# A GNN and mixture-of-experts kernel: low halves formed on VectorE, and the fourth message sum moved behind the last FFN chunk

## The chip, the cores and the metric

The kernel runs on one core of one Trainium2 chip. The metric is the device time of one execution in microseconds, as the median of several.

## What is computed

10,000 nodes with 512 features, 10,000 edges sorted by destination. A graph layer and a mixture of eight small experts follow each other, each behind a layer norm and with a residual:

```python
n = layernorm(x)
mean = segment_sum(n[src], dst) / max(degree, 1)
x = x + relu(concat([n, mean]) @ w.T)            # w: 512 x 1024
m = layernorm(x)
probs = softmax(m @ Wr + br)                      # 8 experts, the best 2 kept
for e in range(8):
    out += cw[:, e] * (relu(m @ W1[e] + b1[e]) @ W2[e] + b2[e])   # 512 -> 64 -> 512
x = x + out
```

## The kernel before, in words

Nodes lie along the free dimension, in 20 blocks of 512 (the last block, taken first, is narrower), features on the 128 partitions in four chunks. The eight experts together form a hidden layer of 512. Every product is made of three matmuls: each operand is split into a rounded high half and a low half (value minus high half), and hi x hi, hi x lo and lo x hi are summed. So each matrix operand costs a copy on ScalarE (the high half) and a subtraction (the low half).

The instruction order of every engine is written by hand. Function `iteration(k, i, q)` of each engine is one **round**; three rounds are written out, then a hardware loop runs two rounds eight times, then the last rounds are written out. Within a round three blocks are in work at once: the GNN layer of block i (flag `z`), the experts of block i-1 (flag `h`), and the loading and scaling of own rows of block i+1 (`x_next`) and i+2 (`own`). The four 128-node tiles of block i+1 are summed over their edges in steps 0 to 3 (`SUMMED`), while the tile after each is given its statistics and weights (`WEIGHED`).

The order on TensorE in one round: GNN chunks 0 to 3 on the neighbour means (`gnn_chunk`, lines 970 to 972; the first waits for all four low halves of the means, `s_mtlo`), the logits transposed (line 996) between them, GNN chunk 4, the gates transposed (line 1003), message sum 0 (line 934), then GNN chunks 5 to 7 on the own rows with gate spreading (line 1011) and hidden chunks (lines 1017 to 1020) between them, message sums 1 and 2, the first three chunks of the second expert layer (`ffn_chunk`, lines 1032 to 1037), message sum 3, the fourth chunk, and the router product (`route`, lines 987 to 990; it waits for the four low halves of x1 and that of the squares). Each message sum adds one-hot matmuls into the one PSUM bank `m_ps`.

A message passes four engines: GpSimd gathers the rows (line 541); VectorE takes statistics (lines 1238, 1242), one-hot and weight (1248, 1251, 1254), and after ScalarE's first guess of the rsqrt (721, 723) makes scale and shift with three Newton steps and two products (1259 to 1268); ScalarE applies them twice, as f32 and as f16 high half (727, 732); GpSimd subtracts (568, `message_lo`); TensorE sums. ScalarE then copies the high half of the mean (762) and VectorE the low half (1316).

GpSimd also scales the own rows (`own_scale`, line 609) and forms three low halves: of the own rows (`own_lo`, line 613, tile `xs_lo`), of the gated first expert layer (`hidden_lo`, line 617, tile `hd_lo`) and of x1, the output of the graph layer (`x1_low`, line 622, tile `x1_lo`, shown as x_lo), four of each in a round. VectorE makes the gating product (1427), x1 (1421), the sum of squares (1433, 1439), its low half (1443), the rsqrt of the own rows (1119 to 1126), the routing (1332 to 1414) and the output (1448). SyncE issues the loads: a chunk of own rows (line 405) is loaded when the low half two chunks before it has been taken, since two buffers (`xst`) alternate. The products of a hidden chunk leave two buffers (`hid`) in the same way: a copy of spread gates waits for the low half two before it.

Of the kernel before, what the change touches and what calls it, by code (L numbers as in the profile page):

```python
# [28 lines left out]
def moe_gnn_kernel(nc, x, xt, edges, dst, w_gnn, w_router, b_router, w1, b1, w2, b2, out):  # L29
# [25 lines left out]
    with ctx:  # L55
# [429 lines left out]
        def _(pool):  # L485
# [125 lines left out]
            def own_lo(k, i, c, n):  # L611
                pool.wait_ge(s_xshi, num(k, i, 4, c + 1))
                pool.tensor_tensor(xs_lo[:, c, 0:n], xst[:, c % 2, 0:n], f32(xs_hi[:, c, 0:n]), op=ALU.subtract).then_inc(s_xslo, 1)  # L613

            def hidden_lo(k, i, c, n):
                pool.wait_ge(s_hhi, num(k, i, 4, c + 1))
                pool.tensor_tensor(hd_lo[:, c, 0:n], hid[:, c % 2, 0:n], f32(hd_hi[:, c, 0:n]),  # L617
                                   op=ALU.subtract).then_inc(s_hlo, 1)

            def x1_low(k, i, c, n):  # L620
                pool.wait_ge(s_x1hi, num(k, i, 4, c + 1))
                pool.tensor_tensor(x1_lo[:, c, 0:n], ring[:, i % 2, c, 0:n], f32(x1_hi[:, c, 0:n]),
                                   op=ALU.subtract).then_inc(s_x1lo, 1)

# [13 lines left out]
            def iteration(k, i, q):  # L638
                z, h, x_next = live(q, 0), live(q, -1), live(q, 1)
                n_x = width(q, 1)  # L640
# [3 lines left out]
                if x_next:  # L644
                    for c in range(2):
                        own_scale(k, i + 1, c, n_x)
                    for c in range(2):
                        own_lo(k, i + 1, c, n_x)
                edges(k, i, 1, q)
                if h:  # L650
                    hidden_lo(k, i - 1, 0, width(q, -1))
                if x_next:
                    for c in range(2, 4):
                        own_scale(k, i + 1, c, n_x)
                if h:
                    hidden_lo(k, i - 1, 1, width(q, -1))
                edges(k, i, 2, q)
                if h:
                    hidden_lo(k, i - 1, 2, width(q, -1))
                if x_next:  # L660
                    for c in range(2, 4):
                        own_lo(k, i + 1, c, n_x)
                if q is not None and q == -1:
                    weight_lo(2 * KC, 4 * KC)
                if h:
                    hidden_lo(k, i - 1, 3, width(q, -1))
                if z:
                    for c in range(KC):
                        x1_low(k, i, c, width(q, 0))
# [5 lines left out]
        def _(act):  # L675
# [147 lines left out]
            def iteration(k, i, q):  # L823
# [66 lines left out]
                guess_of(k, i, 3, q)  # L890
                mean_of(k, i, 3, q)
                messages_of(k, i, 3, q)
# [5 lines left out]
        def _(pe):  # L898
# [145 lines left out]
            def iteration(k, i, q):  # L1044
# [41 lines left out]
                sums(3)  # L1086
                if h:
                    ffn_chunk(k, i - 1, KC - 1, n_h, z)
                if z:
                    if q is not None and q == 0:  # L1090
                        pe.wait_ge(s_wrc, 6)
                    route(k, i, n_z)
# [5 lines left out]
        def _(dve):  # L1098
# [341 lines left out]

            def squares_lo(k, i, n):
# [8 lines left out]
            def iteration(k, i, q):  # L1450
                z, h, own = live(q, 0), live(q, -1), live(q, 2)
                n_z, n_h = width(q, 0), width(q, -1)
# [26 lines left out]
                if own:  # L1479
                    own_stat(k, i + 2, 0)  # L1480
                    own_stat(k, i + 2, 1)

# [3 lines left out]
                if own:  # L1486
                    own_stat(k, i + 2, 2)
                    own_stat(k, i + 2, 3)
# [8 lines left out]
                if summed[1]:  # L1497
                    mean_lo(k, i, 1)
                if own:
# [9 lines left out]
                if z:  # L1509
                    squares_first(k, i, n_z)  # L1510
                    squares_rest(k, i, n_z)
                if summed[2]:
# [9 lines left out]
                if weighed[2]:  # L1522
                    first_scale(k, i, 2)
                if z:
                    squares_lo(k, i, n_z)
# [52 lines left out]
```

## Time and profile before

| what | value |
|---|---|
| median of 3 runs | 1572.11 us |
| lowest and highest | 1569.99, 1574.06 us |
| the profiled execution | 1572.62 us |
| its span, first to last instruction | 1571.0 us |
| TensorE clock granted, mean | 0.856 of full speed |
| busy share: TensorE, VectorE, ScalarE, GpSimd | 75%, 65%, 34%, 48% |
| DMA | 145.42 MB, mean 93 GB/s |

A busy share tells how long an engine had an instruction in it, not whether it got on: an instruction that is held up by another engine counts as busy. PE is TensorE, DVE VectorE, ACT ScalarE, POOL GpSimd, SP SyncE. A name with q behind it is the engine's sequencer.

### The profile page before, as it was taken

What the parts mean: (1) busy time and instruction counts of PE and PEld (TensorE: products, weight loads), DVE (VectorE), ACT (ScalarE), POOL (GpSimd) and SP (SyncE); (2) the same over time, 40 slices, a digit from 0 to 9 for tenths busy, and PEclk for the clock granted to TensorE, in tenths of its full rate; (3) what the DMA queues carried; (4) which work ended last, traced back from release to release, by engine and by line L of the source; (5) the groups of instructions that cost most, each with busy time, mean ns of one, the idle gap of its engine ahead of it and who ended that gap; (6) DMA issues with size and microseconds to landing.
All of it is one profiled execution on the core that took longest, in us unless ns stands there. A gap on an engine that the chain in (4) does not pass through costs nothing.

```text
span 1571.0 us, 24667 instructions
## 1 busy us (share of the span) xinstructions
PE 1185.7 (75%) x5482; PEld 922.0 (59%) x5483; DVE 1022.3 (65%) x2628; ACT 530.7 (34%) x1028; POOL 756.5 (48%) x665
## 2 busy tenths in 40 slices
PE   2323868979797797979779797886969695646697
PEld 2223756757576575757657576665747574434575
DVE  7576767676675766667576676768586868436532
ACT  1134324332333324234342433433342434235121
POOL 4465446354544644454464544545454555345321
PEclk7556989989898898989889898988979798867798
DMA  2444232423423252442325243241414141311100
GB/s 81 130 123 136 72 107 67 142 71 119 121 76 114 62 153 64 115 129 67 124 53 153 79 114 116 66 139 37 152 29 149 43 147 28 120 54 39 57 27 27
DMA packets 101909, 145.42 MB, mean 93 GB/s; under 512 B 34725, under 2 KB 46581, under 8 KB 101680
## 3 DMA queue, kind: packets, MB, share of 16 engines
q1 hardware_dynamic: 86616, 97.12, 20.8%
q0 software_dynamic: 14336, 46.17, 10.7%
q14 instruction: 207, 1.70, 0.4%
q8 instruction: 22, 0.36, 0.1%
q10 hardware_dynamic: 728, 0.08, 0.0%
HBM read 122.75 MB, written 20.64 MB: 91 GB/s over the span
## 4 chain that ended last, share of the span: by engine, by line
PE 39%; issue 22%; DVE 21%; ACT 8%; POOL 4%; DVEq 3%; DMA 3%; ACTq 1%; POOLq 0%; SPq 0%
PE yz_ps L970 7%; PE yz_ps L971 7%; PE yz_ps L972 7%; PE r_ps L987 2%; PE yz_ps L1035 2%; PE m_ps L934 2%; DVE ring L1421 2%; PE yz_ps L1036 2%; PE yz_ps L1037 2%; DVE stat L1113 2%; POOL halves L568 2%; ACT x_hi L800 2%; DMA x_in<-in_x 2%; ACT halves L732 2%; DVEq L364 2%
## 5 line engine op out<-in xcount | busy, mean ns | idle before, releaser
L934 PE MATMUL m_ps<-onehot,halves 128*128 128x128 f16 x936 | 90.4, 257 | 297.6 <-POOL halves L568 297.4
L934 PEld LDWEIGHTS m_ps<-onehot,halves 128*128 128x128 f16 x936 | 69.4, 115 | 324.4 <-POOL halves L568 313.5
L568 POOL TENSOR_TENSOR halves<-arena,halves 128x512 f16<-128x512 f32 x117 | 135.7, 1161 | 226.5 <-ACT halves L732 184.2
L541 POOL DMA_INDIRECT arena<-in_x,edge x160 | 164.8, 1030 | 114.7 <-DMA edge<-edge_list 71.2
L617 POOL TENSOR_TENSOR hd_lo<-arena,hd_hi 128x512 fp32r<-128x512 f32 (+1 forms) x80 | 101.8, 1273 | 209.0 <-ACT hd_hi L789 208.4
L613 POOL TENSOR_TENSOR xs_lo<-arena,xs_hi 128x512 fp32r<-128x512 f32 (+1 forms) x80 | 106.6, 1353 | 158.8 <-ACT xs_hi L784 158.8
L727 ACT ACTIVATE arena<-arena,shift,scale 128x512 f32<-128x512 f32 x117 | 95.0, 812 | 192.8 <-DVE shift L1268 183.9
L1035 PE MATMUL yz_ps<-hd_hi,w_hi 128*128 128x512 f32 (+1 forms) x320 | 143.6, 449 | 0.0
L1036 PE MATMUL yz_ps<-hd_hi,w_lo 128*128 128x512 f32 (+1 forms) x320 | 139.5, 436 | 0.0
L1037 PE MATMUL yz_ps<-hd_lo,w_hi 128*128 128x512 f32 (+1 forms) x320 | 137.5, 430 | 0.0
L1019 PE MATMUL h_ps<-x_hi,w_lo 128*128 128x512 f32 (+1 forms) x320 | 135.8, 425 | 0.0
L1018 PE MATMUL h_ps<-x_lo,w_hi 128*128 128x512 f32 (+1 forms) x320 | 135.2, 422 | 0.0
L1017 PE MATMUL h_ps<-x_hi,w_hi 128*128 128x512 f32 (+1 forms) x320 | 134.7, 421 | 0.0
L1238 DVE TENSOR_SCALAR rel<-edge,rdeg 128x2 f32<-128x2 int32 x80 | 79.1, 989 | 84.1 <-issue 80.2
L970 PE MATMUL yz_ps<-xs_hi,wg_hi 128*128 128x512 f32 (+1 forms) x320 | 130.5, 408 | 0.0
L970 PE MATMUL yz_ps<-mt_hi,wg_hi 128*128 128x512 f32 (+1 forms) x320 | 128.7, 402 | 1.7 <-DVE mt_lo L1316 1.7
L1242 DVE BATCH_NORM_STATS2 stat_e<-arena 128x6 f32<-128x512 f32 x176 | 112.7, 679 | 25.1 <-DMA arena<-in_x,edge_further 15.3
L972 PE MATMUL yz_ps<-xs_hi,wg_lo 128*128 128x512 f32 (+1 forms) x320 | 126.6, 396 | 0.0
L971 PE MATMUL yz_ps<-xs_lo,wg_hi 128*128 128x512 f32 (+1 forms) x320 | 126.5, 395 | 0.0
L971 PE MATMUL yz_ps<-mt_lo,wg_hi 128*128 128x512 f32 (+1 forms) x320 | 126.2, 394 | 0.0
L972 PE MATMUL yz_ps<-mt_hi,wg_lo 128*128 128x512 f32 (+1 forms) x320 | 126.0, 394 | 0.0
L1254 DVE SCALAR_TENSOR_TENSOR weighted<-onehot,rdeg 128x128 f32<-128x128 f16 x176 | 120.1, 717 | 0.0
(191 smaller groups left out, 2611.2 us busy)
## 6 DMA issues: line engine op xcount, KB each, us to landing
x_in<-in_x SPq DMA_DIRECT2D x76, 256.0 KB
arena<-in_xt SPq DMA_DIRECT2D x76, 256.0 KB, 4.3
ring<-in_xt SPq DMA_DIRECT2D x19, 1024.0 KB, 8.2
out<-ring SPq DMA_DIRECT2D x76, 256.0 KB, 2.1
rdeg<-deg_rows SPq DMA_DIRECT2D x80, 64.5 KB, 3.3
rstd_b<-rstd_rows SPq DMA_DIRECT2D x20, 256.0 KB, 4.3
arena<-in_x,edge POOLq DMA_INDIRECT x160, 4.1
ring<-in_w_gnn SPq DMA_DIRECT2D x2, 1024.0 KB, 8.8
```

Source lines behind the costliest of these rows:

```text
L541: pool.indirect_dma_start(out=raw[:, slot, a, :], out_offset=None, in_=x[:, :], in_offset=bass.IndirectOffsetOnAxis(ap=edges[:, a, 0:1], a ...
L568: pool.tensor_tensor(msg_lo[:, a, :], msg[:, a, :], msg_hi[:, a, :], op=ALU.subtract).then_inc(s_mlo, 1)
L934: last = nc.tensor.matmul(m_ps[:, c * P:(c + 1) * P], part[:, a, c * P:(c + 1) * P], onehot[:, place + a, :], start=first and c == 0 and p ...
L970: nc.tensor.matmul(yz[oc][:, 0:n], wg_hi[:, kc, f], hi[:, c, 0:n], start=step == 0, stop=False)
L971: nc.tensor.matmul(yz[oc][:, 0:n], wg_hi[:, kc, f], lo[:, c, 0:n], start=False, stop=False)
L972: last = nc.tensor.matmul(yz[oc][:, 0:n], wg_lo[:, kc, f], hi[:, c, 0:n], start=False, stop=step == 2 * KC - 1)
L1017: nc.tensor.matmul(hb[hc % 2][:, 0:n], w1_hi[:, c, f], x1_hi[:, c, 0:n], start=c == 0, stop=False)
L1018: nc.tensor.matmul(hb[hc % 2][:, 0:n], w1_hi[:, c, f], x1_lo[:, c, 0:n], start=False, stop=False)
L1019: nc.tensor.matmul(hb[hc % 2][:, 0:n], w1_lo[:, c, f], x1_hi[:, c, 0:n], start=False, stop=False)
L1035: nc.tensor.matmul(yz[oc][:, 0:n], w2_hi[:, kc, f], hd_hi[:, kc, 0:n], start=False, stop=False)
L1036: nc.tensor.matmul(yz[oc][:, 0:n], w2_lo[:, kc, f], hd_hi[:, kc, 0:n], start=False, stop=False)
L1037: last = nc.tensor.matmul(yz[oc][:, 0:n], w2_hi[:, kc, f], hd_lo[:, kc, 0:n], start=False, stop=kc == KC - 1)
```

## The change

GpSimd's `own_lo`, `hidden_lo` and `x1_low` are removed and the same three functions are written for VectorE, with the same semaphores. Their places in VectorE's order are written by hand. On TensorE message sum 3 moves behind the fourth chunk of the second expert layer. On ScalarE the messages of step 3 go ahead of the mean of step 3, and on VectorE the output rows go ahead of the low half of that mean.

```diff
 gpsimd
-            def own_lo(k, i, c, n):
-                pool.wait_ge(s_xshi, num(k, i, 4, c + 1))
-                pool.tensor_tensor(xs_lo[:, c, 0:n], xst[:, c % 2, 0:n], f32(xs_hi[:, c, 0:n]), op=ALU.subtract).then_inc(s_xslo, 1)
...
                 edges(k, i, 0, q)
-                if x_next:
-                    for c in range(2):
-                        own_scale(k, i + 1, c, n_x)
-                    for c in range(2):
-                        own_lo(k, i + 1, c, n_x)
+                if live(q, 1):
+                    own_scale(k, i + 1, 0, width(q, 1))
+                    own_scale(k, i + 1, 1, width(q, 1))
                 edges(k, i, 1, q)
-                if h:
-                    hidden_lo(k, i - 1, 0, width(q, -1))
-                if x_next:
-                    for c in range(2, 4):
-                        own_scale(k, i + 1, c, n_x)
-                if h:
-                    hidden_lo(k, i - 1, 1, width(q, -1))
+                if live(q, 1):
+                    own_scale(k, i + 1, 2, width(q, 1))
+                    own_scale(k, i + 1, 3, width(q, 1))
                 edges(k, i, 2, q)
-                if h:
-                    hidden_lo(k, i - 1, 2, width(q, -1))
-                if x_next:
-                    for c in range(2, 4):
-                        own_lo(k, i + 1, c, n_x)
...
-                if h:
-                    hidden_lo(k, i - 1, 3, width(q, -1))
-                if z:
-                    for c in range(KC):
-                        x1_low(k, i, c, width(q, 0))
                 edges(k, i, 3, q)
 scalar
                 guess_of(k, i, 3, q)
+                messages_of(k, i, 3, q)
                 mean_of(k, i, 3, q)
-                messages_of(k, i, 3, q)
 tensor
+                if h:
+                    ffn_chunk(k, i - 1, KC - 1, n_h, z)
                 sums(3)
-                if h:
-                    ffn_chunk(k, i - 1, KC - 1, n_h, z)
 vector
+            def x1_low(k, i, c, n):
+                dve.wait_ge(s_x1hi, num(k, i, 4, c + 1))
+                dve.tensor_tensor(x1_lo[:, c, 0:n], ring[:, i % 2, c, 0:n], f32(x1_hi[:, c, 0:n]), op=ALU.subtract).then_inc(s_x1lo, 1)
...
                     own_stat(k, i + 2, 1)
+                if x_next:
+                    own_lo(k, i + 1, 0, n_x)
+                    own_lo(k, i + 1, 1, n_x)
                 if h:
                     gated(k, i - 1, 0, n_h)
                 if own:
                     own_stat(k, i + 2, 2)
+                if h:
+                    hidden_lo(k, i - 1, 0, n_h)
+                if own:
                     own_stat(k, i + 2, 3)
...
                     mean_lo(k, i, 1)
+                if h:
+                    hidden_lo(k, i - 1, 1, n_h)
                 if own:
                     own_rstd(k, i + 2)
...
                     squares_first(k, i, n_z)
+                if h:
+                    hidden_lo(k, i - 1, 2, n_h)
+                if z:
                     squares_rest(k, i, n_z)
+                if x_next:
+                    own_lo(k, i + 1, 2, n_x)
+                    own_lo(k, i + 1, 3, n_x)
...
                     first_scale(k, i, 2)
+                if h:
+                    hidden_lo(k, i - 1, 3, n_h)
                 if z:
+                    for c in range(KC):
+                        x1_low(k, i, c, n_z)
                     squares_lo(k, i, n_z)
...
                     first_scale(k, i, 3)
+                if h:
+                    out_rows(k, i - 1, n_h)
                 if summed[3]:
                     mean_lo(k, i, 3)
-                if h:
-                    out_rows(k, i - 1, n_h)
```

## Rows read from the trace of the kernel before

**Rows 1.** the page, busy time by engine (us, share of the span, instructions).

```profile
PE 1185.7 (75%) x5482; PEld 922.0 (59%) x5483; DVE 1022.3 (65%) x2628; ACT 530.7 (34%) x1028; POOL 756.5 (48%) x665
```

**Rows 2.** the waits (us in total, times, longest us).

```profile
PE m_ps L934 <- POOL halves L568: 297.4, 49, 22.2
```

**Rows 3.** busy time by stretch (length, busy us of each engine, clock, DMA).

```profile
154.87:218.19 63.32, 46.30 (x255) 38.69 (x254) 44.51 (x122) 22.28 (x48) 32.55 (x29) 0.86 0.27 73
218.19:1032.90 814.71, 685.25 (x3066) 530.25 (x3064) 550.37 (x1464) 282.08 (x556) 404.96 (x338) 0.90 0.35 102
1032.90:1339.93 307.03, 246.65 (x1153) 191.65 (x1152) 221.10 (x504) 118.86 (x220) 153.72 (x132) 0.88 0.31 92
1339.93:1479.78 139.85, 79.41 (x400) 60.97 (x398) 73.03 (x207) 50.75 (x90) 68.23 (x62) 0.72 0.20 59
```

**Rows 4.** groups by line: busy us, mean ns; idle before them.

```profile
L617 POOL TENSOR_TENSOR hd_lo<-arena,hd_hi 128x512 fp32r<-128x512 f32 (+1 forms) x80 | 101.8, 1273 | 209.0 <-ACT hd_hi L789 208.4
...
L613 POOL TENSOR_TENSOR xs_lo<-arena,xs_hi 128x512 fp32r<-128x512 f32 (+1 forms) x80 | 106.6, 1353 | 158.8 <-ACT xs_hi L784 158.8
...
L622 POOL TENSOR_TENSOR x_lo<-ring,x_hi 128x512 fp32r<-128x512 f32 (+1 forms) x80 | 97.6, 1249 | 0.2 <-ACT x_hi L800 0.2
```

**Rows 5.** timeline of TensorE in one round (start us, us).

```profile
799.62 0.50 PE L1011 MATMUL r_ps<-rows,spread 128*128 128x512 f32 x1 [2.37 <-ACT arena L795]
...
814.17 0.39 PE L1037 MATMUL yz_ps<-hd_lo,w_hi 128*128 128x512 f32 x1
...
822.92 1.03 PE L934 MATMUL m_ps<-onehot,halves 128*128 128x128 f16 x8 [8.36 <-POOL halves L568]
...
824.71 0.63 PE L1037 MATMUL yz_ps<-hd_lo,w_hi 128*128 128x512 f32 x1
...
831.03 0.39 PE L970 MATMUL yz_ps<-mt_hi,wg_hi 128*128 128x512 f32 x1
```

**Rows 6.** timeline of VectorE in the same round.

```profile
788.71 4.37 DVE L1238 TENSOR_SCALAR rel<-edge,rdeg 128x2 f32<-128x2 int32 x1 [1.49 <-issue]
...
801.80 2.48 DVE L1421 SCALAR_TENSOR_TENSOR ring<-yz_ps,ring 128x512 f32<-128x512 f32 x4
...
807.11 2.39 DVE L1439 TENSOR_TENSOR sqs<-sqs,arena 128x512 f32<-128x512 f32 x2 [1.63 <-ACT arena L805]
...
811.78 0.67 DVE L1427 SCALAR_TENSOR_TENSOR arena<-h_ps,arena 128x512 f32<-128x512 f32 x1
...
816.13 0.88 DVE L1259 SCALAR_TENSOR_TENSOR newton<-guess 128x2 f32<-128x2 f32 x1 [1.80 <-ACT guess L723]
...
825.13 0.68 DVE L1316 SCALAR_TENSOR_TENSOR mt_lo<-m_ps,mt_hi 128x512 fp32r<-128x512 f32 x1
```

**Rows 7.** timeline of GpSimd in the same round.

```profile
790.52 2.52 POOL L609 TENSOR_TENSOR arena<-arena,rstd_b 128x512 f32<-128x512 f32 x2
...
814.50 4.93 POOL L622 TENSOR_TENSOR x_lo<-ring,x_hi 128x512 fp32r<-128x512 f32 x4
```

**Rows 8.** timeline of VectorE in a heavy round.

```profile
1084.40 10.62 DVE L1254 SCALAR_TENSOR_TENSOR weighted<-onehot,rdeg 128x128 f32<-128x128 f16 x1
...
1101.98 0.68 DVE L1316 SCALAR_TENSOR_TENSOR mt_lo<-m_ps,mt_hi 128x512 fp32r<-128x512 f32 x1
```

**Rows 9.** timeline of GpSimd in the same heavy round.

```profile
1089.84 5.03 POOL L622 TENSOR_TENSOR x_lo<-ring,x_hi 128x512 fp32r<-128x512 f32 x4
```

**Rows 10.** durations of two lines (ns: least/median/most).

```profile
L1254 DVE SCALAR_TENSOR_TENSOR weighted<-onehot,rdeg x176: 247/280/10617, 58.2 to 1466.3; 128x128 f32<-128x128 f16 x176
...
L1119 DVE SCALAR_TENSOR_TENSOR newton_s<-guess_s x20: 154/1246/1255, 23.8 to 1301.9; 128x4 f32<-128x4 f32 x20
```

**Rows 11.** timeline of SyncE in the light round.

```profile
785.17 1.02 SPq L405 DMA_DIRECT2D arena<-in_xt  x2
```

**Rows 12.** DMA issues (KB each, median us to landing).

```profile
arena<-in_xt SPq DMA_DIRECT2D x76, 256.0 KB, 4.3
```

**Rows 13.** timeline of TensorE at the end of the heavy round.

```profile
1107.74 0.40 PE L970 MATMUL yz_ps<-mt_hi,wg_hi 128*128 128x512 f32 x1
```

More of the change, by code:

```diff
@@ L609, in own_scale @@
                 pool.tensor_tensor(xst[:, c % 2, 0:n], xst[:, c % 2, 0:n], rstd_b[:, 0:n], op=ALU.mult).then_inc(s_xs, 1)
-            def own_lo(k, i, c, n):
-                pool.wait_ge(s_xshi, num(k, i, 4, c + 1))
-                pool.tensor_tensor(xs_lo[:, c, 0:n], xst[:, c % 2, 0:n], f32(xs_hi[:, c, 0:n]), op=ALU.subtract).then_inc(s_xslo, 1)
[L615 to L623, printed above, removed]
             pool.wait_ge(s_pre, 22)
@@ L638, in iteration @@
             def iteration(k, i, q):
-                z, h, x_next = live(q, 0), live(q, -1), live(q, 1)
-                n_x = width(q, 1)
                 if q is not None and q == -1:
@@ L1085, in iteration @@
                         ffn_chunk(k, i - 1, kc, n_h, z)
-                sums(3)
                 if h:
                     ffn_chunk(k, i - 1, KC - 1, n_h, z)
+                sums(3)
                 if z:
@@ L1439, in squares_rest, with own_lo, hidden_lo @@
                     dve.tensor_tensor(sqs[:, 0:n], sqs[:, 0:n], sqa[:, a, 0:n], op=ALU.add).then_inc(s_sqs, 1)
+            def own_lo(k, i, c, n):
+                dve.wait_ge(s_xshi, num(k, i, 4, c + 1))
+                dve.tensor_tensor(xs_lo[:, c, 0:n], xst[:, c % 2, 0:n], f32(xs_hi[:, c, 0:n]), op=ALU.subtract).then_inc(s_xslo, 1)
+            def hidden_lo(k, i, c, n):
+                dve.wait_ge(s_hhi, num(k, i, 4, c + 1))
+                dve.tensor_tensor(hd_lo[:, c, 0:n], hid[:, c % 2, 0:n], f32(hd_hi[:, c, 0:n]), op=ALU.subtract).then_inc(s_hlo, 1)
+            def x1_low(k, i, c, n):
+                dve.wait_ge(s_x1hi, num(k, i, 4, c + 1))
+                dve.tensor_tensor(x1_lo[:, c, 0:n], ring[:, i % 2, c, 0:n], f32(x1_hi[:, c, 0:n]), op=ALU.subtract).then_inc(s_x1lo, 1)
             def squares_lo(k, i, n):
@@ L1450, in iteration @@
             def iteration(k, i, q):
-                z, h, own = live(q, 0), live(q, -1), live(q, 2)
-                n_z, n_h = width(q, 0), width(q, -1)
+                z, h, own, x_next = live(q, 0), live(q, -1), live(q, 2), live(q, 1)
+                n_z, n_h, n_x = width(q, 0), width(q, -1), width(q, 1)
                 summed = [tile_live(q, j, SUMMED) for j in range(4)]
```

## The prediction

> **What bounds the kernel now.** I read the page's engine totals first: VectorE is busy for 65% of the span, GpSimd for 48% [rows 1]. Neither is full, so the question is who waits for whom. The list of waits gives one large answer on TensorE: 297.4 us in 49 waits for GpSimd's split of a message tile [rows 2]. That is 19% of the span; it is where a gain has to come from.
>
> Next I cut the span into rounds, each ended by the last router matmul. The twelve rounds from 218.19 to 1032.90 take 814.71 us, 67.9 each; I call them light. The four up to 1339.93 take 76.8 each and have more message items (heavy). One round with many items takes 139.85 [rows 3]. A light round of 63.32 ahead of them makes it thirteen light ones. In each round GpSimd forms twelve low halves, in three groups of 80 over the kernel [rows 4].
>
> In one light round, 762.57 to 830.80, TensorE's timeline shows two holes: 2.37 us ahead of the fourth gate spreading, and 8.36 us ahead of the fourth message sum, at 822.92. The third chunk of the second layer had started its last matmul at 814.17. The fourth chunk stands behind that sum and runs with a duration of 0.63 a matmul where 0.39 is usual, so TensorE pays again after the hole: it is at the 1.2 GHz level there, at 2.4 before. The next round's first GNN chunk starts at 831.03 [rows 5].
>
> Who holds up the sum? The scale for its messages comes from VectorE, and VectorE's own rows are odd: a two-element operation takes 4.37 us at 788.71, two adds 2.39 where four reads of the same width take 2.48, the first small Newton step 0.88 [rows 6]. GpSimd was in a two-input operation each time: the four x1 differences fill 814.50 to 819.43, the scaling pair 790.52 to 793.04 [rows 7]. The 4.37 us end with that pair. So GpSimd's low halves hold VectorE up, VectorE is late with the scale, ScalarE and GpSimd with the message, and TensorE waits. In a heavy round it is worse: a one-hot weighting stands for 10.62 us, till the end of GpSimd's string, whose last four operations end at 1094.87 [rows 8, 9]; the median of its kind is 0.28. The first of the two own-rstd steps has a median of 1.25 and a least of 0.15 [rows 10].
>
> The Trainium skill, "SBUF — State Buffer", section "Who interferes with whom", says that VectorE with two SBUF inputs and GpSimd reading SBUF exclude each other for the whole instruction. By that, one VectorE instruction should wait for one GpSimd instruction, some 1.3 us; the trace shows waits through whole strings. With single waits only, the heavy rounds below would gain nothing from the broken string, and the sum would be about 28 us higher, near 1552.
>
> **What leaves GpSimd.** The three groups: 106.6, 101.8 and 97.6 us, 306 in all, twelve instructions a round of some 1.3 us. GpSimd keeps scaling, message splits and gathers. It issues them earlier, since none is queued behind a low half that waits for ScalarE; the SyncE loads of own-row chunks 2 and 3 need the first two own low halves, which come at the same time as before, 785.
>
> **What VectorE gets.** Twelve two-input operations a round. Four of like width in a string take 2.48 us, 0.62 each [rows 6]: 7.4 us a round, if nothing blocks. They could cost 1.3 each as on GpSimd if the interface is shared badly; I take 0.62, the row of the same engine, and keep the other for the range.
>
> **The light round, step by step, in the times of the round shown.**
> (a) The own low halves 0 and 1 lie mostly in VectorE's wait for the first hidden product, but meet the message split: +0.4. The first hidden low half adds 0.6. The two-element operation would come at 789.7. The loads of chunks 2 and 3 are issued at 785.17 and land 4.3 us later [rows 11, 12], so GpSimd's scaling pair runs from 789.6 to 792.1 and VectorE is free at 792.2 instead of 793.1: -0.9.
> (b) The second hidden low half +0.6; the two own-rstd steps are no longer blocked (1.25 to 0.15 for the first; the second is taken to lose as much, a little less): -2.0.
> (c) The third hidden low half fits in the wait of 1.63 us. The pair of adds 2.39 to 1.4: -1.0. Own low halves 2 and 3: +1.2. The operation behind them is no longer blocked, -0.9, but its register loads, which ran under the blocked adds, now show: +1.1.
> So the fourth gating stands at 811.78 - 1.9 = 809.9.
> (d) Behind it come ScalarE's work and then the scale chain, 816.13 to shortly before 819.9: it needs 1.0 without the x1 differences on GpSimd, -2.7. The fourth hidden low half runs from 815.3 to 815.9. TensorE is done with three chunks by about 813.5 (the smaller hole at 799 shrinks by 0.8), waits 2.4 us, and starts the fourth chunk at 816 in place of 823.7.
> (e) VectorE: +0.6 for that low half, +2.5 for four x1 differences, +1.15 because the message split falls among them. From -4.6 this gives -0.35: the fourth tile's mean would come at 825.13 - 0.35 = 824.8. It now waits for the four output adds, which the new order puts ahead of it: +2.5, 827.3, and 0.68 for itself [rows 6].
> (f) The next round's first chunk needs that mean: 828.0, against 831.03. TensorE finishes chunk, fourth sum and router by 822 to 824, so the hole has moved to here, 4 to 6 us long. The clock was low after the hole at 822.92 [rows 5], so it may be here: 12 matmuls at up to 0.24 more, 2.9; bounds 0 and 2.9, I take 2.0, as the new hole is shorter. VectorE's routing waits behind that chunk, so this is paid in full.
> A light round: -3.0 + 2.0 = -1.0; thirteen: -13.
>
> **Heavy rounds.** In the one shown the fourth mean starts at 1101.98 and the next chunk at 1107.74 [rows 8, 13]. Gone: 10.4 of the 10.62, 2.0 and 0.9 as above, 13.3. Added: 12 x 0.62 less 1.9 in waits, 5.5; 1.15; register loads 1.1; output adds 2.5; 10.3. The mean starts at 1099.0, the chunk at 1099.7: -8.0, with 1.0 for a clock after a shorter hole -7.0. Four: -28. The round of 139.85 us has another string of the same kind behind its low halves, so -7. In the first 155 us and the last 91 I take 0: there the same instructions are either few or beside TensorE.
>
> **The sum.** -13 - 28 - 7 = -48 on a span of 1571.0 is 1523; the profiled run itself took 1572.62, 1.6 more than its span, and 0.5 above the median of three, 1572.11. That gives 1524.
>
> **The reorder** on its own costs nothing on ScalarE: the messages of the fourth step go ahead of the mean, 1.6 us, but VectorE has four output adds to do meanwhile, 2.5 us. If VectorE were already done, the mean would be 1.6 later a round, 27 us.
>
> **Rivals.**
> A, more is gained: the clock holds through the new hole and the two-element operation gets in ahead of the scaling pair. Light rounds -3.0 - 1.0 = -4.0, thirteen -52; heavy -8.0, four -32; -8: 1480. For it: the hole is split in three. Against: after 8.36 us the clock was low.
> B, the change does not free VectorE in the heavy rounds: it is caught by another string (the scaling pair and a message split remain). Then only -13: 1572 - 13 = 1559. For it: a string ending elsewhere could hold as long. Against: with the low halves gone the longest string is 2.52 and 1.2 us.
> C, slower: VectorE becomes the bound in every round. Its new operations have two SBUF inputs and each can be caught by what GpSimd still does. I counted two clashes a round. Four more of 1.2 us are 4.8 on the chain to the fourth mean, in 17 rounds 82 us: 1524 + 82 = 1606. It decides from 2.4 further clashes a round (48 / 17 / 1.2). For it: the mean that starts the round is now the last thing VectorE does. Against: GpSimd's remaining two-input work is 9 to 10 us in 67. The page named above gives this rival its rule, that both engines share the second read interface; where the clashes fall only the rows say.
> **Chances.** The forecast 0.52, A 0.22, B 0.12, C 0.14. The likeliest is 1524. From 1475 to 1580 holds all but the tail of A and most of C, about 0.8; the forecast's own range is 1500 to 1550 (clock loss 0 to 2.9, 13 x 2 us either way). A change of 0.3%, 5 us, is about what can be told here. Faster: 0.52 less 0.02, 0.22, and 0.08 of B: 0.80. Same: 0.06. Slower: 0.14.
>
> **What the profile after would show.** GpSimd about 450 us busy, VectorE 900 to 1000; the 10.62 us weighting gone; the first own-rstd step near 0.2 in place of 1.25. On TensorE the hole at the fourth sum replaced by one of 2 to 3 us at the fourth chunk (waiting for VectorE's low half) and one of 4 to 6 at the round's first GNN chunk, waiting for the fourth mean. Light rounds near 67, heavy ones near 70. I am wrong if the first-chunk hole is over 8 us (C), or absent with rounds under 65 (A); or if small VectorE operations are still held for over 3 us.

## The result, and the profile after

The changed kernel takes 1483.18 us, median of four runs (1480.54 to 1485.43), against 1571.05 beside it: a ratio of 0.9439, interval 0.9415 to 0.9464. That is 88 us less. The forecast was 1524, with a range of 1475 to 1580: the direction and the range hold, the likeliest value was 41 us too high. Line numbers above about 640 are 32 less in the new file.

The page's busy times answer to [rows 1]:

```profile
PE 1163.2 (78%) x5482; PEld 896.8 (60%) x5483; DVE 1011.9 (68%) x2868; ACT 527.7 (36%) x1028; POOL 470.7 (32%) x425
```

GpSimd is 286 us less busy. VectorE took over 240 instructions, some 150 us at 0.62 each (an estimate), and is still 10 us less busy than before: what it paid for them, it had lost to being held. TensorE runs the same 5482 matmuls in 22.5 us less, at a mean granted clock of 0.888 in place of 0.856. The low halves are gone from GpSimd's strings, and with them the longest holds of the rounds. The weighting of the one-hot and the first own-rstd step, least/median/most in ns, answer to [rows 10]:

```profile
L1222 DVE SCALAR_TENSOR_TENSOR weighted<-onehot,rdeg x176: 248/280/3343, 58.8 to 1382.1; 128x128 f32<-128x128 f16 x176
```

```profile
L1087 DVE SCALAR_TENSOR_TENSOR newton_s<-guess_s x20: 147/150/275, 23.6 to 1240.2; 128x4 f32<-128x4 f32 x20
```

By rounds (length first, in us; the answer to [rows 3]):

```profile
156.73:216.61 59.88, 47.64 (x255) 39.77 (x253) 39.78 (x125) 20.67 (x46) 18.30 (x16) 0.86 0.24 65
216.61:993.98 777.37, 681.12 (x3066) 519.39 (x3064) 556.16 (x1609) 279.99 (x556) 229.91 (x194) 0.94 0.38 106
993.98:1268.12 274.14, 236.37 (x1154) 183.83 (x1152) 203.42 (x564) 120.35 (x225) 98.42 (x85) 0.92 0.36 106
1268.12:1393.37 125.25, 74.03 (x400) 56.51 (x398) 67.58 (x220) 50.93 (x90) 53.94 (x50) 0.77 0.26 77
```

The twelve light rounds went from 814.71 to 777.37 us (64.8 each), the one ahead of them from 63.32 to 59.88, the four heavy ones from 307.03 to 274.14, the long one from 139.85 to 125.25. In order: -37.3, -3.4, -32.9, -14.6, together -88.2. The span is 87.2 shorter (1571.0 to 1483.8); the stretch ahead of these rounds grew by 1.9 and the one after them shrank by 0.8. Of the 40 us by which the forecast of -48 fell short, 28 are in the thirteen light rounds, 5 in the heavy ones and 8 in the long one.

One light round of the changed kernel on TensorE (start us, us), the answer to [rows 5]; the round is 733.79 to 798.95:

```profile
738.29 0.79 PE L938 MATMUL yz_ps<-mt_hi,wg_hi 128*128 128x512 f32 x1 [4.10 <-DVE mt_lo L1284]
...
743.70 0.42 PE L964 MATMUL r_ps<-ident,arena 18*128 18x18 f32 x4
...
776.80 0.50 PE L979 MATMUL r_ps<-rows,spread 128*128 128x512 f32 x1 [1.57 <-ACT arena L763]
...
792.88 0.50 PE L1003 MATMUL yz_ps<-hd_hi,w_hi 128*128 128x512 f32 x1 [2.68 <-DVE hd_lo L1415]
...
795.79 0.40 PE L902 MATMUL m_ps<-onehot,halves 128*128 128x128 f16 x4
...
803.36 0.80 PE L938 MATMUL yz_ps<-mt_hi,wg_hi 128*128 128x512 f32 x1 [4.02 <-DVE mt_lo L1284]
```

The hole of 8.36 us ahead of the message sum is gone. In its place there are three: 4.10 us ahead of the round's first chunk, 1.57 ahead of the fourth gate spreading, 2.68 ahead of the fourth chunk. The first chunk takes 5.4 us to the transposes, where it took 2.9 before:

```profile
833.93 0.42 PE L996 MATMUL r_ps<-ident,arena 18*128 18x18 f32 x4
```

Its first matmul takes 0.79 us where it took 0.39 [rows 5]. After the 4.10 us hole the granted clock is 0.50, TensorE is at 1.2 GHz in place of 2.4; behind the hole of 2.68 us it is at 2.4 (length, busy us of each engine, clock, DMA):

```profile
738.30:743.70 5.40, 5.40 (x12) 3.78 (x12) 0.00 (x0) 0.00 (x0) 0.83 (x1) 0.50 0.51 144
...
792.80:795.80 3.00, 2.92 (x13) 2.19 (x13) 3.00 (x5) 1.06 (x2) 1.66 (x1) 1.00 0.01 3
```

In the kernel before, a stretch that begins 1.5 us behind its smaller hole of 2.37 us was at 1.2 GHz as well, which the prediction did not count:

```profile
801.10:804.50 3.40, 3.40 (x9) 2.30 (x7) 3.33 (x7) 1.06 (x1) 2.50 (x3) 0.50 0.30 36
```

So the length of a hole alone doesn't tell whether the clock falls behind it: 2.37 us before, it did, 2.68 after, it didn't. The waits of the whole kernel (us in total, times, longest) show the three holes again; the first line answers to [rows 2]:

```profile
PE m_ps L902 <- POOL halves L568: 153.7, 30, 20.9
...
DVE rel L1206 <- issue: 65.9, 48, 2.0
PE yz_ps L938 <- DVE mt_lo L1284: 59.7, 18, 4.1
...
PE yz_ps L1003 <- DVE hd_lo L1415: 29.9, 13, 4.8
```

And the same round on VectorE, the answer to [rows 6]:

```profile
737.47 0.68 DVE L1284 SCALAR_TENSOR_TENSOR mt_lo<-m_ps,mt_hi 128x512 fp32r<-128x512 f32 x1
744.16 0.16 DVE L1300 TENSOR_SCALAR mean<-r_ps 128x4 f32<-128x4 f32 x1 [6.01 <-PE r_ps L964]
...
767.45 2.81 DVE L1206 TENSOR_SCALAR rel<-edge,rdeg 128x2 f32<-128x2 int32 x1 [1.48 <-issue]
...
777.60 2.48 DVE L1389 SCALAR_TENSOR_TENSOR ring<-yz_ps,ring 128x512 f32<-128x512 f32 x4
...
782.90 1.42 DVE L1407 TENSOR_TENSOR sqs<-sqs,arena 128x512 f32<-128x512 f32 x2 [0.83 <-ACT arena L773]
784.24 1.28 DVE L1411 TENSOR_TENSOR xs_lo<-arena,xs_hi 128x512 fp32r<-128x512 f32 x2
785.50 0.23 DVE L1206 TENSOR_SCALAR rel<-edge,rdeg 128x2 f32<-128x2 int32 x1
...
786.83 0.67 DVE L1395 SCALAR_TENSOR_TENSOR arena<-h_ps,arena 128x512 f32<-128x512 f32 x1
...
791.18 0.16 DVE L1227 SCALAR_TENSOR_TENSOR newton<-guess 128x2 f32<-128x2 f32 x1 [1.80 <-ACT guess L691]
...
792.14 0.68 DVE L1415 TENSOR_TENSOR hd_lo<-arena,hd_hi 128x512 fp32r<-128x512 f32 x1
792.75 3.46 DVE L1419 TENSOR_TENSOR x_lo<-ring,x_hi 128x512 fp32r<-128x512 f32 x4
...
796.13 0.68 DVE L1423 TENSOR_TENSOR hd_lo<-sqs,hd_hi 128x512 fp32r<-128x512 f32 x1
796.74 0.34 DVE L1206 TENSOR_SCALAR rel<-edge,rdeg 128x2 f32<-128x2 int32 x1
...
802.63 0.68 DVE L1284 SCALAR_TENSOR_TENSOR mt_lo<-m_ps,mt_hi 128x512 fp32r<-128x512 f32 x1
809.18 0.16 DVE L1300 TENSOR_SCALAR mean<-r_ps 128x4 f32<-128x4 f32 x1 [5.88 <-PE r_ps L964]
```

Beside it the kernel before, two rows of the same engine: the first operation of step 3 with 1.05 us of idle time ahead, and the start of the routing.

```profile
821.62 0.23 DVE L1238 TENSOR_SCALAR rel<-edge,rdeg 128x2 f32<-128x2 int32 x1 [1.05 <-issue]
...
834.39 0.16 DVE L1332 TENSOR_SCALAR mean<-r_ps 128x4 f32<-128x4 f32 x1 [4.76 <-PE r_ps L996]
```

GpSimd in that round, the answer to [rows 7]: the scaling pair still holds VectorE's 767.45, and the message split falls into the four x1 differences, 3.46 us where 2.48 would do.

```profile
767.68 2.54 POOL L609 TENSOR_TENSOR arena<-arena,rstd_b 128x512 f32<-128x512 f32 x2
...
794.00 1.66 POOL L568 TENSOR_TENSOR halves<-arena,halves 128x512 f16<-128x512 f32 x1 [14.68 <-ACT halves L700]
```

Another cause of the late message would be that GpSimd's split stood in its order behind the low halves. In the round before it did not wait for them: GpSimd was idle for 2.27 us ahead of it, until ScalarE had the message ready (and for 3.70 us in the heavy round shown).

```profile
821.71 1.15 POOL L568 TENSOR_TENSOR halves<-arena,halves 128x512 f16<-128x512 f32 x1 [2.27 <-ACT arena L727]
```

### The profile page after: what moved, and what is told of

Its sections match the earlier page's. It is cut to its first block, busy times and chain, and to the rows that moved or that the text cites. A ratio compares the mean times of both kernels' runs of the same rounds, so it can differ in the third digit from the quotient of the medians.

```text
span 1483.8 us, 24595 instructions
## 1 busy us (share of the span) xinstructions
PE 1163.2 (78%) x5482; PEld 896.8 (60%) x5483; DVE 1011.9 (68%) x2868; ACT 527.7 (36%) x1028; POOL 470.7 (32%) x425
## 4 chain that ended last, share of the span: by engine, by line
DVE 29%; PE 29%; issue 20%; ACT 11%; DVEq 4%; DMA 3%; POOL 1%; ACTq 1%; POOLq 0%; SPq 0%
PE yz_ps L938 7%; PE yz_ps L939 7%; PE yz_ps L940 7%; DVE x_lo L1419 3%; DVE ring L1428 3%; ACT halves L700 2%; ACT x_hi L768 2%; DVE ring L1389 2%; DVE stat L1081 2%; DMA x_in<-in_x 2%; DVE arena L1395 2%; DVE mt_lo L1284 2%; DVEq L364 2%; ACT mt_hi L730 2%; DVE xs_lo L1411 1%
## 5 line engine op out<-in xcount | busy, mean ns | idle before, releaser
L902 PE MATMUL m_ps<-onehot,halves 128*128 128x128 f16 x936 | 80.9, 240 | 153.9 <-POOL halves L568 153.7
L938 PE MATMUL yz_ps<-mt_hi,wg_hi 128*128 128x512 f32 (+1 forms) x320 | 141.7, 443 | 59.7 <-DVE mt_lo L1284 59.7
L1003 PE MATMUL yz_ps<-hd_hi,w_hi 128*128 128x512 f32 (+1 forms) x320 | 130.0, 406 | 29.9 <-DVE hd_lo L1415 29.9
L939 PE MATMUL yz_ps<-mt_lo,wg_hi 128*128 128x512 f32 (+1 forms) x320 | 137.0, 428 | 0.0
L940 PE MATMUL yz_ps<-mt_hi,wg_lo 128*128 128x512 f32 (+1 forms) x320 | 136.5, 426 | 0.0
L1004 PE MATMUL yz_ps<-hd_hi,w_lo 128*128 128x512 f32 (+1 forms) x320 | 128.3, 401 | 0.0
L938 PEld LDWEIGHTS yz_ps<-mt_hi,wg_hi 128*128 128x128 f32 x320 | 67.3, 210 | 83.6 <-DVE mt_lo L1284 31.3
L1284 DVE SCALAR_TENSOR_TENSOR mt_lo<-m_ps,mt_hi 128x512 fp32r<-128x512 f32 x80 | 55.2, 689 | 85.1 <-ACT mt_hi L730 85.1
L689 ACT ACTIVATE ln_v<-mv,eps_col 128x2 f32<-128x2 f32 x88 | 25.6, 291 | 246.3 <-DVE mv L1219 246.3
L609 POOL TENSOR_TENSOR arena<-arena,rstd_b 128x512 f32<-128x512 f32 (+1 forms) x80 | 100.0, 1271 | 26.6 <-DMA arena<-in_xt 25.8
```

What stands on the lines that cost most here:

```text
L902: last = nc.tensor.matmul(m_ps[:, c * P:(c + 1) * P], part[:, a, c * P:(c + 1) * P], onehot[:, place + a, :], start=first and c == 0 and p ...
L938: nc.tensor.matmul(yz[oc][:, 0:n], wg_hi[:, kc, f], hi[:, c, 0:n], start=step == 0, stop=False)
L939: nc.tensor.matmul(yz[oc][:, 0:n], wg_hi[:, kc, f], lo[:, c, 0:n], start=False, stop=False)
L940: last = nc.tensor.matmul(yz[oc][:, 0:n], wg_lo[:, kc, f], hi[:, c, 0:n], start=False, stop=step == 2 * KC - 1)
L1003: nc.tensor.matmul(yz[oc][:, 0:n], w2_hi[:, kc, f], hd_hi[:, kc, 0:n], start=False, stop=False)
L1004: nc.tensor.matmul(yz[oc][:, 0:n], w2_lo[:, kc, f], hd_hi[:, kc, 0:n], start=False, stop=False)
```

## The experiments

All were timed beside the kernel before; ratios are to it, with their intervals. For comparison between them 0.001 is 1.6 us. Each computes the whole output.

**The moves alone, the reorder alone.** The moves without the reorder:

```diff
+                sums(3)
                 if h:
                     ffn_chunk(k, i - 1, KC - 1, n_h, z)
-                sums(3)
...
+                mean_of(k, i, 3, q)
                 messages_of(k, i, 3, q)
-                mean_of(k, i, 3, q)
...
+                if summed[3]:
+                    mean_lo(k, i, 3)
                 if h:
                     out_rows(k, i - 1, n_h)
-                if summed[3]:
-                    mean_lo(k, i, 3)
```

> Changed kernel, but with the old order of the fourth message sum, the messages and mean of step 3 on ScalarE, and mean and output rows on VectorE. If the gain comes from GpSimd's low halves no longer holding VectorE: TensorE waits about 5.7 us ahead of the fourth sum in place of 2.5 and 4.1 at two places, so the time stays at 1483 to 1495 us. If it comes from the reorder: 1545 us or more.

1449.33 us, ratio 0.9231 (0.9208 to 0.9254). Faster than the changed kernel by 0.021, some 33 us. Its waits:

```profile
PE m_ps L902 <- POOL halves L568: 227.6, 44, 20.9
```

One hole ahead of the sum, larger in total than in the changed kernel (227.6 against 153.7), and next to none at the first and the fourth chunk (1.7 us in one wait). The reorder moved 74 us of waits away from the sum and bought 88 elsewhere, ahead of the first and the fourth chunk. TensorE is also busy for 21 us less without it (1142.3 against 1163.2), at a granted clock of 0.897 against 0.888.

The reverse, the kernel before with only the three swaps (tensor, scalar, vector):

```diff
-                sums(3)
                 if h:
                     ffn_chunk(k, i - 1, KC - 1, n_h, z)
+                sums(3)
...
+                messages_of(k, i, 3, q)
                 mean_of(k, i, 3, q)
-                messages_of(k, i, 3, q)
...
+                if h:
+                    out_rows(k, i - 1, n_h)
                 if summed[3]:
                     mean_lo(k, i, 3)
-                if h:
-                    out_rows(k, i - 1, n_h)
```

> The kernel before with the reorder alone; the low halves stay on GpSimd. If the holds of VectorE are the cause: a light round gains at most the 2.8 us from 831.0 to 828.2 less 2.5 for a low clock, so 1535 to 1570, likeliest 1555. If the reorder is the cause: about 1490.

1537.36 us, ratio 0.9788 (0.9768 to 0.9808): 33 us faster than before: inside the expected range, and twice the 17 us of its likeliest value. The reorder gains where the low halves are on GpSimd and loses as much where they are on VectorE. The moves give 0.077 alone and 0.035 behind the reorder. So the change gains by its moves and would gain more without the reorder; the two parts don't add up.

**One of the three groups.** The four x1 low halves back to GpSimd, rest as changed:

```diff
 gpsimd
+                if live(q, 0):
+                    for c in range(KC):
+                        x1_low(k, i, c, width(q, 0))
                 edges(k, i, 3, q)
 vector
-                    for c in range(KC):
-                        x1_low(k, i, c, n_z)
                     squares_lo(k, i, n_z)
```

> Changed kernel with the four x1 low halves back on GpSimd, ahead of its fourth step. Holds as the cause: the Newton steps are held again (+2.7 us a round), VectorE saves 2.5 us of its own time, the one message split clash goes (-1.0), the heavy rounds get a string of 5 us back: 1490 to 1525, likeliest 1500. If VectorE's own time were the bound and holds did not matter: 1483 - 17 x 3.5 = 1424.

1465.87 us, ratio 0.9325 (0.9307 to 0.9343): neither expectation holds. It is 18 us faster than the changed kernel, not slower, and far from 1424. Its waits:

```profile
PE m_ps L909 <- POOL halves L568: 161.7, 30, 21.0
...
PE yz_ps L1010 <- DVE hd_lo L1422: 69.1, 13, 7.8
...
PE yz_ps L945 <- DVE mt_lo L1291: 12.4, 11, 4.0
```

The hole ahead of the fourth chunk grows from 29.9 to 69.1 us (the second Newton step of the scale chain has a mean of 366 ns again, against 167 in the changed kernel, and the fourth hidden low half is behind it), and that of the first chunk falls from 59.7 to 12.4. What stands late on VectorE decides: with 2.5 us less to do between the scale chain and the fourth mean, it gives back at the first chunk what it loses at the fourth. The prediction's own terms for this group say the same: 2.7 us gained at the scale chain against 2.5 and 1.15 paid behind it, 1 us a round for keeping it on GpSimd; the expectation of this run counted otherwise. By rounds, the thirteen light ones take 24 us less than in the changed kernel, the heavy ones 5 less, and the long one 12 more. So moving this group lengthened the light rounds of the changed kernel and shortened the long one.

Only this group moved, on the kernel before:

```diff
 gpsimd
-                if z:
-                    for c in range(KC):
-                        x1_low(k, i, c, width(q, 0))
 vector
                 if z:
+                    for c in range(KC):
+                        x1_low(k, i, c, n_z)
                     squares_lo(k, i, n_z)
```

> The kernel before with only the four x1 low halves moved to VectorE. Holds as the cause: light rounds lose the 2.7 us of held Newton steps and pay 2.5 us behind the scale, where there was slack, so -2.7 each; heavy rounds lose half of the 10.6 us string: 1525 us (1510 to 1545). If it is the number of instructions on GpSimd, a third of the gain of 88 us: 1542. If reorder: 1571.

1506.52 us, ratio 0.9593 (0.9571 to 0.9614): 64 us, more than expected. A light round is 2.8 us shorter, near the expected 2.7, a heavy one 6.6. One group of three brings over half of the moves' 121 us. On GpSimd this group ran beside the scale chain; what counts is which ones are moved, and in which order of the rest, more than how many.

**Are strings held through?** On the kernel before, low halves on GpSimd wait for the low half ahead of them, so that the string has gaps; nothing else is changed. A hidden low half right ahead of a scaling pair gets none.

```diff
 gpsimd, own_lo
+                if c % 2:
+                    pool.wait_ge(s_xslo, num(k, i, 4, c))
                 pool.wait_ge(s_xshi, num(k, i, 4, c + 1))
 gpsimd, x1_low
+                if c == 0 and (not isinstance(k, int) or i > 0):
+                    wait_apart(pool, (s_hlo, num(k, i - 1, 4, 4)))
+                elif c:
+                    pool.wait_ge(s_x1lo, num(k, i, 4, c))
                 pool.wait_ge(s_x1hi, num(k, i, 4, c + 1))
 gpsimd, iteration
+                if x_next and h:
+                    wait_apart(pool, (s_xslo, num(k, i + 1, 4, 4)))
                 if h:
                     hidden_lo(k, i - 1, 3, width(q, -1))
```

> The kernel before, with each of GpSimd's low halves waiting for the one ahead of it to be finished, so that they don't follow without a gap. If VectorE is held through a string because GpSimd's instructions follow each other directly: the 10.6 us hold falls to some 1.3, heavy rounds 5 to 8 us shorter, 1535 to 1555. If a string holds VectorE anyway, or the holds are not what costs: 1572 to 1580.

1540.34 us, ratio 0.9808 (0.9772 to 0.9844): 30 us from nothing but added waits on GpSimd, with the same work on every engine. In a heavy round the weighting gets in at the first gap. VectorE's row, then GpSimd's two around its end at 1069.40:

```profile
1066.26 3.14 DVE L1262 SCALAR_TENSOR_TENSOR weighted<-onehot,rdeg 128x128 f32<-128x128 f16 x1
```

```profile
1067.96 1.29 POOL L615 TENSOR_TENSOR xs_lo<-arena,xs_hi 128x512 fp32r<-128x512 f32 x1
1069.41 1.37 POOL L615 TENSOR_TENSOR xs_lo<-arena,xs_hi 128x512 fp32r<-128x512 f32 x1 [0.16 <-POOL xs_lo L615]
```

The hold of 10.62 us has become one of 3.14, over two operations of GpSimd, and a pause of 0.16 us ended it. All weightings, in ns, against a most of 10617 before:

```profile
L1262 DVE SCALAR_TENSOR_TENSOR weighted<-onehot,rdeg x176: 248/280/4630, 58.3 to 1429.0; 128x128 f32<-128x128 f16 x176
```

The most is now 4.63 us, at places where a hidden low half and the second scaling pair follow a gather without a gap. So VectorE can be held for more than one instruction of GpSimd when these follow each other directly. The Trainium skill ("SBUF — State Buffer", section "Who interferes with whom") describes the lock as one for the whole instruction; the measurement goes further, and it decides.

Two things of the expectation failed. The longest hold didn't fall to 1.3 us, and a heavy round is 2.8 us shorter, not 5 to 8, though its hold is some 7 us shorter; the thirteen light rounds together gave 14 us. Nor does the gain show where the prediction looked for it: TensorE waits for the message for 292.5 us in place of 297.4, and 23 of the 35 us by which the profiled span is shorter are TensorE's own busy time (1162.6 in place of 1185.7), at a granted clock of 0.868 in place of 0.856. That the gaps gain is shown; by which path is not. And 30 us is what they gain, of the 121 us of the moves: how much of the rest is holding and how much that a low half takes 0.62 us on VectorE for some 1.3 on GpSimd was not separated.

**What did the forecast miss?** Two waits ahead of VectorE's register loads of steps 2 and 3, for results that VectorE itself has just issued:

```diff
+                if x_next:
+                    wait_apart(dve, (s_xslo, num(k, i + 1, 4, 4)))
                 if summed[2]:
                     further_items(k, i, 2)
...
+                if z:
+                    wait_apart(dve, (s_sqlo, num(k, i, 1, 1)))
                 if summed[3]:
                     further_items(k, i, 3)
```

> Changed kernel with two waits added on VectorE ahead of its register loads of steps 2 and 3, for its own low halves just issued. If the register loads now run under the string of low halves, and this is what the forecast missed: they show again, +1.1 to 1.7 us at each place, 17 rounds, 1515 to 1540 us. If they were never hidden: 1483 to 1488.

1551.45 us, ratio 0.9873 (0.984 to 0.9907): 68 us slower than the changed kernel, beyond the expected range; a light round is 68.2 us, 3.4 more than in the changed kernel. The idle time ahead of the first operation of a step is there again:

```profile
816.74 1.28 DVE L1411 TENSOR_TENSOR xs_lo<-arena,xs_hi 128x512 fp32r<-128x512 f32 x2
819.79 0.23 DVE L1206 TENSOR_SCALAR rel<-edge,rdeg 128x2 f32<-128x2 int32 x1 [1.76 <-issue]
```

```profile
DVE rel L1206 <- issue: 125.4, 84, 2.1
```

It is 125.4 us in all, against 65.9 in the changed kernel and 84.6 before. Without the waits, VectorE's sequencer can load its registers while the engine still has instructions to do, and two or more low halves in front hide 1.7 us of it. A wait for the last of them takes this away, and the time grows by about what is idle (59.5 us) and a little more.

**Which part of the reorder costs?** The changed kernel with the mean first again on ScalarE and VectorE, while the sum stays behind the chunk:

```diff
+                mean_of(k, i, 3, q)
                 messages_of(k, i, 3, q)
-                mean_of(k, i, 3, q)
...
+                if summed[3]:
+                    mean_lo(k, i, 3)
                 if h:
                     out_rows(k, i - 1, n_h)
-                if summed[3]:
-                    mean_lo(k, i, 3)
```

> Changed kernel with the mean of step 3 ahead of the messages on ScalarE and ahead of the output rows on VectorE again; the message sum stays behind the fourth chunk. If the output rows ahead of the mean are what made the reorder cost 34 us: the first chunk of a round starts 2.4 us earlier, its hole of 4.1 us falls under 2, 1440 to 1455 us. If the cost lies in TensorE's own order (the wait for the fourth hidden low half): no change, 1483.

1430.02 us, ratio 0.9088 (0.9058 to 0.9118), 10 us under the expected range. With the moves alone at 0.9231 and the changed kernel at 0.9439: moving the sum gains 0.014, 22 us; setting output rows and messages ahead of the mean costs 0.035, 55 us. The waits:

```profile
PE m_ps L902 <- POOL halves L568: 153.5, 31, 20.9
...
PE yz_ps L938 <- DVE ring L1428: 24.5, 13, 2.3
```

The first chunk's wait is 24.5 us in place of 59.7, and its releaser is now the output row that frees its bank.

**Taking the first chunk off the mean.** TensorE starts the round with an own-row chunk, whose operands have long been there:

```diff
-                own = step >= KC
-                c = step - KC if own else step
+                own = step == 0 or step > KC
+                c = (step - KC if step else 0) if own else step - 1
...
-                if step == 0:
+                if step == 1:
...
-                if step == KC - 1:
+                if step == KC:
                     last.then_inc(s_zm, 1)
```

> Changed kernel, but TensorE takes own-row chunk 0 first and then the four mean chunks. If the late low half of the fourth mean is the bound: the hole of 4.1 us and the low clock behind it go, and the routing starts 4 us earlier: 1405 to 1440 us. If VectorE's amount of work is the bound whatever waits for it: 1475 or more.

1416.45 us, ratio 0.9005 (0.8969 to 0.904). The waits:

```profile
PE m_ps L902 <- POOL halves L568: 147.7, 30, 20.9
...
PE yz_ps L938 <- DVE ring L1428: 14.2, 13, 1.7
```

The first chunk waits for 14.2 us in all, with the same work on VectorE. A light round is 60.0 us in place of 64.8. So VectorE's amount of work was not the bound; what TensorE could start without the mean was.

**Two idle stretches of VectorE.** On top of that edit, the fourth hidden low half in VectorE's wait for the guess of step 2:

```diff
                     mean_lo(k, i, 2)
+                if h:
+                    hidden_lo(k, i - 1, 3, n_h)
                 if weighed[2]:
                     first_scale(k, i, 2)
-                if h:
-                    hidden_lo(k, i - 1, 3, n_h)
```

> Own-row chunk 0 first on TensorE, and on VectorE the fourth hidden low half ahead of the scale of step 2, in VectorE's wait of 1.8 us for ScalarE's guess. If that wait is idle for VectorE: its chain shortens by 0.6 us a light round and TensorE's hole of 2.7 us ahead of the fourth chunk goes, 1400 to 1410 us. If the chain of VectorE has another bound: 1416 as without it.

1408.52 us, ratio 0.8964 (0.8946 to 0.8983), as expected, though the interval still overlaps that of the run before it. The wait for the fourth hidden low half goes from 35.2 us to 2.5, but the one for the message grows from 147.7 to 184.0: most of the hole has moved. And the wait itself shortened, on ScalarE:

```diff
                 mean_of(k, i, 2, q)
+                guess_of(k, i, 2, q)
                 if z:
                     for c in range(KC):
                         x1_high(k, i, c, n_z)
-                guess_of(k, i, 2, q)
```

> As the one before, and on ScalarE the guess of step 2 ahead of the four x1 high halves. If VectorE is the bound of the round now: its 1.8 us of waiting for the guess go, 13 to 17 rounds, 1375 to 1395 us. If TensorE has become the bound: no more than 5 us under the one before.

1392.55 us, ratio 0.8855 (0.883 to 0.8879), the fastest version: 180 us under the kernel before and 91 under the changed one. What the hold by the second scaling pair still costs stays open: with that pair behind GpSimd's step 2 the engines wait for each other in a circle, and there is no time.

**The reorder once more, in this version.** First the mean ahead again:

```diff
+                mean_of(k, i, 3, q)
                 messages_of(k, i, 3, q)
-                mean_of(k, i, 3, q)
...
+                if summed[3]:
+                    mean_lo(k, i, 3)
                 if h:
                     out_rows(k, i - 1, n_h)
-                if summed[3]:
-                    mean_lo(k, i, 3)
```

> As guess_early, with the mean of step 3 ahead of the messages on ScalarE and ahead of the output rows on VectorE. With an own-row chunk first, the mean is no longer late, and the output rows free the banks that this chunk needs: later output rows now hold it up. Equal to guess_early or up to 15 us slower; if the mean still bounds the round, 20 us faster.

1396.68 us, ratio 0.8887 (0.8865 to 0.891): 4 us above the fastest with intervals that overlap, so not told apart. Then the sum ahead of the chunk as well:

```diff
+                sums(3)
                 if h:
                     ffn_chunk(k, i - 1, KC - 1, n_h, z)
-                sums(3)
```

> As mean_and_guess, and the fourth message sum ahead of the fourth chunk again, so the whole reorder undone. The sum's message comes some 2 us behind the third chunk's end, and the chunk would have filled that wait: 5 to 25 us slower than guess_early, 1398 to 1418. If the sum behind the chunk only ever costs, as it did without the other edits: 1350 to 1390.

1432.36 us, ratio 0.9111 (0.9082 to 0.9139): 36 us slower than with the sum behind the chunk, and 40 above the fastest, more than the expected 5 to 25. TensorE's waits for the message, in this kernel and in the fastest one (173.6 in the version with the mean ahead):

```profile
PE m_ps L902 <- POOL halves L568: 214.2, 42, 21.0
```

```profile
PE m_ps L902 <- POOL halves L568: 173.4, 44, 20.9
```

So the two parts of the reorder are worth different things in each surrounding. With the mean ahead of the output rows, the sum behind the chunk gains 22 us in the changed kernel and 36 us here. The output rows ahead of the mean cost 55 us in the changed kernel, where the mean starts the round, and nothing that can be told here. That the start of the round makes this difference is the likeliest reading; this version also has the two edits of VectorE's idle stretches, and it was not tried without them.

## Why the prediction was right or wrong

**Where TensorE's time goes.** The forecast named three holes and what ends each. 4 to 6 us at the first chunk, waiting for the fourth mean: 4.10. 2 to 3 at the fourth chunk, waiting for the hidden low half: 2.68. The smaller one less by 0.8: 1.57 from 2.37. The fourth chunk was to start 7.7 us earlier; counted from the start of the routing it is 8.8 (57.55 to 48.72). Right.

**The steps of VectorE,** each from the start of the routing (766.16 before, 744.16 after) to the row named:

| step | forecast, change | before | after | measured, change |
|---|---|---|---|---|
| (b) first x1 row, 801.80 | -2.3 | 35.64 | 33.44 | -2.2 |
| (c) fourth gating, 811.78 | -1.9 | 45.62 | 42.67 | -2.95 |
| (d) scale chain of step 2 done, start of the next operation (819.88 before, 792.14 after) | -4.6 | 53.72 | 47.98 | -5.7 |
| (e) fourth mean, 825.13 | +2.15 | 58.97 | 58.47 | -0.5 |
| (f) fourth mean to the next routing | -3.15 | 9.26 | 6.55 | -2.7 |
| the round | -1.0 | 68.23 | 65.02 | -3.2 |

The step that failed in the light round is one term, the register loads. Step (c) charged +1.1 for them, since they would show behind the short low halves. They don't: the operation at 785.50 starts with no idle time, and in step (e), where the forecast kept the 1.05 us of before, the one at 796.74 has none either. That is 2.15 of the 2.65 us by which (e) is off. The run with late loads shows what they are worth when they do show: 68 us over the kernel. The clock term in (f) was 2.0 and came out at 2.5. The other 0.5 in (e) was not looked into. In thirteen rounds 2.15 us are 28, as much as the light rounds gained beyond the forecast.

**Heavy rounds:** -32.9 for -28. The 10.6 us hold of the weighting is gone, its longest is 3.34; the same two register-load terms, 2.15 us in four rounds, are 8.6 and would more than close the gap; this was not taken apart. **The long round:** -14.6 for -7; only its one string was counted.

**The rivals.** The time is that of A (1480), the mechanism it named is not: the clock did fall at the first chunk (0.79 for its first matmul), and the two-element operation was caught by the scaling pair, 2.81 us. A's light round of -4.0 was nearly reached, at -3.2, by another way. B is out: a heavy round gained 8.2 us. C: clashes were two a round, as counted, xs_lo 1.90 us for two and x_lo 3.46 for four.

**The signs.** GpSimd was to be busy for about 450 us and is for 470.7, VectorE for 900 to 1000 and is for 1011.9, light rounds near 67 take 64.8 and heavy ones near 70 take 68.5. One sign of being wrong did come: small VectorE operations held for over 3 us. The weighting is held for up to 3.34 us, by a scaling pair behind a gather. Step (a) had counted such a hold in the light round at 2.5 us, and it is 2.81; in the heavy rounds it had none.

**The reorder** was priced in the steps, +2.5 for the output rows, but never against leaving it out. That comparison would have shown it: the moves alone are 33 us faster. The sentence that it costs nothing on ScalarE looked at one engine; the mean that waited behind the output rows was the round's start, as step (f) itself says.

**The strings.** The prediction took holds through whole strings from the row of 10.62 us, against the rule of the Trainium skill ("SBUF — State Buffer", section "Who interferes with whom"), by which it put the time near 1552. The heavy rounds gained 32.9 us, and with gaps in the string the hold ended at the first one: the trace's reading holds. What a hold costs does not follow from its length: with gaps it was some 7 us shorter, the heavy round 2.8.

## What to carry to other kernels

An engine's busy time can be time in which it is held; count the excess of each line over its own least duration before you call it work, and try moving what holds it even if that gives it more to do. That excess does not measure the gain: in the run with gaps VectorE's busy time fell by 12 us (1022.3 to 1010.4), the kernel's by 30. When an edit has two parts, price each with and without the other: here the reorder gained 33 us on the old kernel and lost 33 on the moved one. For a value that starts the next round, ask first what else the round could start with.

## What the runs showed of the hardware

Two-input operations of GpSimd that follow each other directly held one VectorE instruction for 10.6 us in the heavy rounds, and for 11.86 us at 1452.42 in the kernel before. In the changed kernel one is still held for 10.70 us ahead of the rounds, at 87.80, over eight weight low halves on GpSimd. Pauses of 0.16 us and more between them let VectorE in, cut the longest hold of the weighting to 4.6 us and made the kernel 30 us faster. In other places VectorE got in after each (the Newton steps of 0.88 us and its two followers in the kernel before), so which of the two happens was not settled. Register loads of VectorE's sequencer, 1.7 us, cost nothing behind two low halves that wait for nothing, and their full length behind a wait for the last of them (1.76 us in the round shown).

The granted clock of TensorE was 0.50 behind holes of 4.10 and 2.37 us and 1.00 behind one of 2.68 us. What decides between them was not worked out.
